# Cross attention on one core: maxima in the layout of the scores, scores eight units behind them

## The chip, the cores and the metric

One Trainium2 chip, one of its NeuronCores. The metric is the device time of one execution in microseconds, as the median of a few runs. Engines: TensorE (PE; PEld is its weight load), VectorE (DVE), ScalarE (ACT), GpSimd (POOL) and SyncE (SP), which here only issues DMAs.

## The reference

Four transformer blocks work on x of 32 batches, 100 tokens and 128 channels, with a context of 1444 tokens per batch. Blocks 0, 1 and 3 have a cross attention with 16 heads of 8 channels (block 2 has an attention of its own kind and a mixture of experts). Cut to what matters:

```python
kv = ctx @ W_kv + b_kv                      # ctx: 32 x 1444 x 128; in blocks 1 and 3 (counted from 0) its layer norm
k, v = split(kv)                            # 16 heads of 8
s = einsum('bqhd,bkhd->bhqk', q, k) / sqrt(8)
attn = softmax(s, axis=-1)                  # over 1444 keys
out = einsum('bhqk,bkhd->bqhd', attn, v)    # 100 queries
```

Block 3 also scales and shifts the normed context per batch ("modulated").

## The kernel before, in words

The kernel is a row of stages that each go over all 32 batches. The helper `cross_attend` writes three of them: cross0 (raw context), cross1 and cross3 (`normed=True`). A stage is a loop over periods b. Each engine has its own program, and they meet on semaphores. A period does four things for different batches:

- prep for p = b + 2: project keys and values of the context, split queries and keys into three bf16 parts each, and pack them by DMA into `qx` and `kx` (three slots each, by p mod 3). Six products of parts (`TERMS`) stand for one f32 product. Two heads of a pair sit in partitions 0 to 63 and 64 to 127 (`SLOT`). SyncE issues 2 DMAs of zeros (L844), 12 of query parts (L848) and 12 of key parts (L855); each key DMA moves 64 rows of 1444 elements onto 8 partitions. All count on `packed_in`. GpSimd splits the queries (helper lines L497, L498, L492, L493) once the previous packing has landed, and then the keys (L492, L493), for which ScalarE has written the first part (L1092) and VectorE the rest (L1126).
- nxt for n = b + 1: 24 units of maxima. Unit u takes one pair of heads and a third of the keys: two matmuls (L1025) with the queries as weights, so that the result is 100 queries by 482 keys for each head, and one VectorE maximum over keys (L1178).
- now for b: the maxima become a shift. VectorE reduces them (L1163), TensorE turns them (L975), VectorE casts them (L1171), and two DMAs (L836) put them into the first `MROWS` rows of each slot of `qx`, where the ones in `kx` add them to the scores. Then 24 units of scores: unit u takes 121 keys and four pairs, four matmuls (L1004) with keys as weights and 200 columns (queries of both heads, block-diagonal in `qx`). ScalarE takes the exponential of 121 x 800 (L1107). `values` (L1038) multiplies with v and ones and adds up in one PSUM bank, which VectorE finishes (L517 to L525) after the next shift.
- load for b + 3: the next context, issued by GpSimd (L893; for normed stages tokens at L886 and L888), whose statistics VectorE makes between the maxima and GpSimd applies (L905 to L918).

PSUM has eight banks. Scores and maxima share three slots of two banks and alternate; one bank is for the shift, one for the sums. At the head of a period TensorE does all of prep and the turned shift, and only then the units: scores(u), maxima(u), and after each odd u two units of values.

## Time and profile before

| | |
|---|---|
| median of 3 runs | 7076.38 us (7055.99 to 7077.07) |
| the profiled execution | 7069.1 us, span 7067.4 us |
| granted TensorE clock, mean | 0.807 of full speed |
| TensorE busy | 5197.8 us (74%) |
| VectorE busy | 4330.0 us (61%) |
| ScalarE busy | 2950.5 us (42%) |
| GpSimd busy | 1524.4 us (22%) |

Busy times are unions of the intervals of an engine's instructions. Matmuls in different parts of the array run side by side, so the mean of one says less than the busy time of a group. In the timeline a row may stand for several merged instructions (xN); its duration is then that of all, and the bracket tells how long the engine had been idle and what ended it. SPq is the queue of SyncE: its rows are the issue of DMAs, not their landing.

### The profile page before, as it was taken

Reading aid. Unit: us, or ns where it says so; the run is one execution under the profiler, and the core shown is the slowest. Engines: PE = TensorE matmul, PEld = TensorE weight load, DVE = VectorE, ACT = ScalarE, POOL = GpSimd, SP = SyncE. Lnnn points to the kernel's source line nnn. Section 1 sums busy time; section 2 is a strip of 40 time slices with the busy share of each in tenths; the row PEclk is TensorE's granted clock in tenths of the full one; section 3 lists DMA queues with packets and bytes.
Section 4 is the critical chain, followed back from the end, with each engine's and each line's share of the span. In section 5 each row is a group of like instructions: output and inputs, shape, how many; then the busy total and the mean of one; then the engine's idle time right before and its main releaser. Section 6 shows DMA issues by size and latency. Waiting matters only on the chain. (4 is left out here: it accounts for less than half of the span.)

```text
span 7067.4 us, 127283 instructions
## 1 busy us (share of the span) xinstructions
PE 5197.8 (74%) x42256; PEld 3061.9 (43%) x42256; DVE 4330.0 (61%) x7955; ACT 2950.5 (42%) x4202; POOL 1524.4 (22%) x1808
## 2 busy tenths in 40 slices
PE   3654889989854553888888886466685688888887
PEld 2322555555532331544544453255453355444554
DVE  2645778888822554877777783222224577777785
ACT  1221555555532120555555553233221355555554
POOL 1102111111101103333333320000001433333330
PEclk6556999999976555989999997577776799999998
DMA  1202333333300202333333330033200333333331
GB/s 29 39 9 58 72 77 77 78 74 78 62 4 2 43 16 39 74 66 68 70 68 65 69 61 4 14 101 97 69 0 1 74 67 68 71 68 72 67 69 34
DMA packets 326351, 384.51 MB, mean 54 GB/s; under 512 B 164788, under 2 KB 231860, under 8 KB 325592
## 3 DMA queue, kind: packets, MB, share of 16 engines
q1 hardware_dynamic: 301784, 306.28, 21.9%
q0 software_dynamic: 24064, 71.14, 4.3%
q8 instruction: 362, 5.93, 0.4%
q14 instruction: 141, 1.16, 0.1%
HBM read 126.14 MB, written 1.64 MB: 18 GB/s over the span
## 5 line engine op out<-in xcount | busy, mean ns | idle before, releaser
L1178 DVE TENSOR_REDUCE cross_block_max<-cross_psum 100x2 f32<-100x964 f32 x2304 | 2596.5, 1153 | 679.6 <-PE cross_psum L1025 672.0
L1107 ACT ACTIVATE cross_prob<-cross_psum 121x800 f32<-121x800 f32 (+1 forms) x2304 | 1915.1, 838 | 1387.6 <-PE cross_psum L1004 1378.5
L1004 PE MATMUL cross_psum<-cross_q_packed,cross_k_packed 128*121 128x200 bf16 (+1 forms) x9216 | 1359.2, 274 | 350.4 <-DMA cross_q_packed<-cross_shift_rows 271.5
L1004 PEld LDWEIGHTS cross_psum<-cross_q_packed,cross_k_packed 128*121 128x121 bf16 (+1 forms) x9216 | 889.1, 142 | 998.9 <-issue 548.8
L1025 PE MATMUL cross_psum<-cross_k_packed,cross_q_packed 64*100 64x482 bf16 x4608 | 1001.8, 432 | 162.8 <-ACT cross_v_and_ones L1098 45.4
L1038 PE MATMUL cross_psum<-cross_prob,cross_v_and_ones 121*32 121x200 f32 x18432 | 1032.0, 346 | 0.5 <-ACT cross_prob L1107 0.5
L1038 PEld LDWEIGHTS cross_psum<-cross_prob,cross_v_and_ones 121*32 121x32 f32 x18432 | 499.9, 111 | 344.4 <-issue 229.8
L1025 PEld LDWEIGHTS cross_psum<-cross_k_packed,cross_q_packed 64*100 64x100 bf16 x4608 | 290.4, 123 | 557.1 <-ACT cross_prob L1107 229.0
L905 POOL TENSOR_TENSOR cross_rstd<-cross_var_eps,cross_minus_half 121x12 f32<-121x12 f32 x64 | 147.1, 2298 | 1126.6 <-DVE cross_var_eps L1151 1126.6
L961 PE MATMUL cross_psum<-cross_ctx_channels,cross_w 128*128 128x484 f32 (+1 forms) x576 | 316.2, 676 | 72.0 <-DMA cross_ctx_channels<-in_ctx_t 39.9
L493 POOL TENSOR_TENSOR cross_k_part<-cross_k_rest,cross_k_part 128x484 bf16<-128x484 f32 (+1 forms) x288 | 315.6, 1096 | 52.6 <-POOL cross_k_part L492 52.6
L1092 ACT ACTIVATE cross_k_part<-cross_psum,bias_columns 128x484 bf16<-128x484 f32 (+1 forms) x288 | 186.4, 661 | 317.7 <-PE cross_psum L961 160.8
L693 ACT ACTIVATE self_prob<-self_psum 100x800 f32<-100x800 f32 x128 | 105.4, 836 | 458.4 <-PE self_psum L664 458.4
L968 PEld LDWEIGHTS cross_psum<-cross_w,cross_ctx_channels 128*121 128x121 f32 (+1 forms) x2304 | 268.3, 185 | 45.5 <-issue 45.5
L1308 PE MATMUL attend_psum<-attend_prob_turned,attend_ctx_tokens 121*128 121x100 f32 (+1 forms) x768 | 170.0, 419 | 157.0 <-DMA attend_ctx_tokens<-in_ctx_n 157.0
L1126 DVE SCALAR_TENSOR_TENSOR cross_k_rest<-cross_psum,bias_columns,cross_k_part 128x484 f32<-128x484 f32 (+1 forms) x288 | 194.4, 714 | 145.7 <-ACT cross_k_part L1092 143.5
L949 PE MATMUL cross_psum<-constants,cross_ctx_tokens 121*128 121x121 f32 (+1 forms) x768 | 119.5, 315 | 219.2 <-POOL cross_ctx_tokens L918 126.9
L497 POOL CAST cross_q_part<-q_channels 128x100 bf16 (+1 forms) x96 | 26.0, 271 | 1161.5 <-DMA cross_k_packed<-cross_k_part 1161.5
L968 PE MATMUL cross_psum<-cross_w,cross_ctx_channels 128*121 128x128 f32 (+1 forms) x2304 | 268.8, 274 | 0.0
L644 PE MATMUL self_psum<-self_k_packed,self_q_packed 128*100 128x100 bf16 x1024 | 118.5, 292 | 166.5 <-DVE self_minus_max L703 84.3
L1308 PEld LDWEIGHTS attend_psum<-attend_prob_turned,attend_ctx_tokens 121*128 121x128 f32 (+1 forms) x768 | 162.3, 325 | 162.3 <-issue 156.5
L1377 DVE COPY attn_channels<-attend_psum 128x100 f32 (+1 forms) x32 | 8.4, 261 | 328.3 <-PE attend_psum L1308 328.3
(210 smaller groups left out, 5631.5 us busy)
## 6 DMA issues: line engine op xcount, KB each, us to landing
cross_k_packed<-cross_k_part SPq DMA_DIRECT2D x1152, 180.5 KB
cross_ctx_tokens<-in_ctx_n POOLq DMA_DIRECT2D x64, 665.5 KB, 7.8
cross_ctx_channels<-in_ctx_t POOLq DMA_DIRECT2D x32, 722.0 KB, 4.6
attend_ctx_channels<-in_ctx_t SPq DMA_DIRECT2D x32, 722.0 KB, 7.6
attend_ctx_tokens<-in_ctx_n SPq DMA_DIRECT2D x32, 665.5 KB
cross_q_packed<-cross_q_part SPq DMA_DIRECT2D x1152, 12.5 KB
self_q_packed<-self_q_part SPq DMA_DIRECT2D x192, 50.0 KB
self_k_packed<-self_k_part SPq DMA_DIRECT2D x192, 50.0 KB
```

Of the source, the lines that this page charges most:

```text
L493: link(pool.tensor_tensor(parts[2], rest, parts[1], ALU.subtract))
L905: pool.tensor_tensor(rstd[:, :], ve[:, :], half[:, :], ALU.pow).then_inc(rstd_ready, 1)
L961: pe.matmul(ps[:, 2 * t + 1, 0:kn], W[:, 0:P], xt[:, k0:k0 + kn], start=True, stop=True).then_inc(k_ps, 1)
L968: mm = pe.matmul(ps[0:kn, 2 * t, (c % 4) * P:(c % 4 + 1) * P], xt[:, k0:k0 + kn], W[:, P:2 * P], start=True, stop=True)
L1004: mm = pe.matmul(flat[0:kn, base + 200 * i:base + 200 * (i + 1)], kx[r][:, pr, k0:k0 + kn], qx[r][:, pr, :], start=True, stop=True)
L1025: mm = pe.matmul(ps[0:TOK, 2 * slot_of_m(u) + a, 0:MAXK], qx[rn][rows, pr, a * TOK:(a + 1) * TOK], kx[rn][rows, pr, k0:k0 + MAXK], start=T ...
L1038: mm = pe.matmul(ps[32 * j:32 * j + 32, SUM, half_ * 2 * TOK:(half_ + 1) * 2 * TOK], v[r][0:kn, c0:c0 + 32], prob[0:kn, u % RING, j * 2 * ...
L1092: act.activation(kp[0][:, k0:k0 + kn], ps[:, 2 * t + 1, 0:kn], ACT.Identity, bias=col(bk)).then_inc(k1_ready, 1)
L1107: act.activation(prob[0:kn, u % RING, :], flat[0:kn, base:base + 2 * GT], ACT.Exp, scale=ISQ).then_inc(prob_ready, 1)
L1126: dve.scalar_tensor_tensor(krest[:, k0:k0 + kn], ps[:, 2 * t + 1, 0:kn], col(bk), kp[0][:, k0:k0 + kn], ALU.add, ALU.subtract).then_inc(re ...
L1178: dve.tensor_reduce(bmax[:, 2 * u:2 * u + 2], ps[0:TOK, 2 * slot_of_m(u):2 * slot_of_m(u) + 2, 0:MAXK], AX.X, ALU.max).then_inc(max_done, 1)
L1308: mm = pe.matmul(ps[:, 6, 0:TOK], xn[0:rows_of[c], c, :], probT[0:rows_of[c], c, :], start=(c == 0), stop=(c == CHUNKS - 1))
```

## The change

- Keys are taken in 12 chunks of 128 (was 121), the last being the last 128 tokens of the context, so that it overlaps the one before; `tail` and zeros in v keep the doubled tokens from counting twice. `kx` and `kp` rows have 1536 elements.
- Maxima have the layout of the scores: eight matmuls per unit with 64 x 128 keys as weights and 100 queries moving, for four pairs and both heads. VectorE takes the maximum over blocks of 32 keys on 32 x 32 transposed blocks (`apply_transpose`), 128 x 800 to 128 x 25. A second reduction over chunks gives `cmax`, TensorE turns it at unit 1, VectorE reduces again, and the shift goes by one DMA into a DRAM tensor `mflat` and by four DMAs from there into `qx`.
- Scores are eight matmuls per unit of the same shape; `qx` is no longer block-diagonal. They run eight units (`LATE`) behind the maxima: unit u of period b is scores unit u - 8 of batch b, or, for u < 8, unit u + 16 of batch b - 1. There is one more period for what is left over.
- Maxima use banks 0 to 3 in two halves. Banks 4 to 6 are a ring, taken in the order of `RING` by the turned maxima, the transposes T, the projections K and V and the two halves of each unit's scores. The exponential is taken in two halves.
- Prep is no longer at the head: T at units 3 to 5, K at units 6 to 8 (3 to 5 where the context isn't normed), V at units 11 to 13.
- ScalarE writes the keys as f32, and GpSimd makes all three parts: 12 operations instead of 6 (`NKPART`).
- In each unit TensorE issues scores first, then maxima, then values.

```diff
@@ sizes
-            MAXK = CTX // 3 + 1
-            NQPART, NKPART = 4, 6
-            WORK, SUM = 6, 7
+            KW = CHUNKS * P
+            TAIL0 = CTX - P
+            TBLK = 4 * P
+            NQPART, NKPART = 4, 12
+            BANK0, NRING, SUM = 4, 3, 7
+            PROBS = 4
+            LATE = 8
+            TURN_AT = 1
+            T_AT = (3, 4, 5) if normed else ()
+            K_AT = (6, 7, 8) if normed else (3, 4, 5)
+            V_AT = (11, 12, 13)
@@ SyncE
-                                sp.wait_ge(shift_ready, at(b + 1))
+                                sp.wait_ge(shift_chain, at((b + 1) * NSHIFT))
+                                sp.wait_ge(shift_in, at(b * 64))
+                                sp.dma_start(mflat.rearrange("h (r i) -> r h i", i=32), mparts[:, :, :]).then_inc(flat_in, 16)
+                                sp.wait_ge(flat_in, at((b + 1) * 16))
                                 for a in range(2):
-                                    sp.dma_start(qx[r][a * SLOT:a * SLOT + MROWS, :, a * TOK:(a + 1) * TOK],
-                                                 mrows[a * m:(a + 1) * m, :]).then_inc(shift_in, 16)
+                                    for f in range(NHALF):
+                                        g0 = (NHALF * f + a) * GT
+                                        sp.dma_start(qx[r][a * SLOT:a * SLOT + MROWS, COLT * f:COLT * (f + 1), :],
+                                                     mflat[:, g0:g0 + GT].rearrange("h (p q) -> h p q", q=TOK)).then_inc(shift_in, 16)
                             if prep:
                                 sp.wait_ge(score_ps, at(b * NU))
                                 sp.wait_ge(qparts_ready, at((p + 1) * NQPART))
...
-                                sp.wait_ge(k1_ready, at((p + 1) * 3))
                                 sp.wait_ge(kparts_ready, at((p + 1) * NKPART))
@@ GpSimd
+                                    pool.wait_ge(k_ready, at(p * 3 + t + 1))
+                                    split(pool, klink, krest[:, k], [part[:, k] for part in kp], krest[:, k])
@@ TensorE
+                            def maxima(u):
+                                if u == 0:
+                                    pe.wait_ge(packed_in, at((n + 1) * NPACK))
+                                pe.wait_ge(max_done, at(n * NU + u - 1))
+                                k0 = u // 2 * P
+                                base = u % 2 * 1024 + 112
+                                for i in range(8):
+                                    pr, a = 4 * (u % 2) + i // 2, i % 2
+                                    rows = slice(a * SLOT, (a + 1) * SLOT)
+                                    o = base + a * GT + i // 2 * TOK
+                                    mm = pe.matmul(flat[:, o:o + TOK], kx[rn][rows, pr, k0:k0 + P], qx[rn][rows, pr, :],
+                                                   start=True, stop=True, tile_position=(a * SLOT, 0))
+                                mm.then_inc(max_ps, 1)
...
+                            def scores(u):
+                                us, rs = (u - LATE, r) if u >= LATE else (u - LATE + NU, (r + 2) % 3)
+                                if us == 0:
+                                    pe.wait_ge(shift_in, at((b + 1) * 64))
+                                bank_empty("S", u, 0, b)
+                                bank_empty("S", u, 1, b)
+                                k0 = us // 2 * P
+                                for i in range(8):
+                                    pr, a = 4 * (us % 2) + i // 2, i % 2
+                                    rows = slice(a * SLOT, (a + 1) * SLOT)
+                                    mm = pe.matmul(ps[:, bank_of("S", u, a, r), i // 2 * TOK:(i // 2 + 1) * TOK],
+                                                   kx[rs][rows, pr, k0:k0 + P], qx[rs][rows, pr, :],
+                                                   start=True, stop=True, tile_position=(a * SLOT, 0))
+                                mm.then_inc(score_ps, 1)
...
                             for u in range(NU):
-                                if now:
+                                if now and u == TURN_AT:
+                                    turn_maxima(u)
+                                if prep and u in T_AT:
+                                    turn(u, T_AT.index(u))
+                                if prep and u in K_AT:
+                                    project_k(u, K_AT.index(u))
+                                if prep and u in V_AT:
+                                    project_v(u, V_AT.index(u))
+                                if exists("S", u, b):
                                     scores(u)
                                 if nxt:
                                     maxima(u)
@@ ScalarE
-                                    act.activation(prob[0:kn, u % RING, :], flat[0:kn, base:base + 2 * GT], ACT.Exp,
+                                act.wait_ge(score_ps, at(g + 1))
+                                act.wait_ge(pv_done, at(g - PROBS + 1))
+                                for a in range(2):
+                                    act.activation(prob[:, k % PROBS, a, :], ps[:, bank_of("S", u, a, r), 0:GT], ACT.Exp,
                                                    scale=ISQ).then_inc(prob_ready, 1)
@@ VectorE
-                                    dve.tensor_reduce(bmax[:, 2 * u:2 * u + 2],
-                                                      ps[0:TOK, 2 * slot_of_m(u):2 * slot_of_m(u) + 2, 0:MAXK],
-                                                      AX.X, ALU.max).then_inc(max_done, 1)
+                                    dve.tensor_reduce(bmax[:, u, :], flat[:, base:base + 2 * GT].rearrange("p (k i) -> p k i", i=32),
+                                                      AX.X, ALU.max, apply_transpose=True).then_inc(max_done, 1)
```

## Rows read from the trace of the kernel before

**Rows 1.** The page, part 1: engine, busy us, share, instructions.
```profile
PE 5197.8 (74%) x42256; PEld 3061.9 (43%) x42256; DVE 4330.0 (61%) x7955; ACT 2950.5 (42%) x4202; POOL 1524.4 (22%) x1808
```

**Rows 2.** Line L1163 in cross0, cross1, cross3: ns min/median/max, first and last start.
```profile
L1163 DVE TENSOR_REDUCE cross_minus_max<-cross_block_max x32: 202/203/205, 661.7 to 1951.9; 100x16 f32<-100x48 f32 x32
...
L1163 DVE TENSOR_REDUCE cross_minus_max<-cross_block_max x32: 202/203/205, 2829.8 to 4254.9; 100x16 f32<-100x48 f32 x32
...
L1163 DVE TENSOR_REDUCE cross_minus_max<-cross_block_max x32: 202/203/205, 5573.7 to 6985.9; 100x16 f32<-100x48 f32 x32
```

**Rows 3.** Timeline of TensorE, one pair of units in cross0: start us, us.
```profile
1309.63 0.56 PE L1004 MATMUL cross_psum<-cross_q_packed,cross_k_packed 128*121 128x200 bf16 x4
1310.11 0.41 PE L1025 MATMUL cross_psum<-cross_k_packed,cross_q_packed 64*100 64x482 bf16 x2
...
1311.45 0.89 PE L1038 MATMUL cross_psum<-cross_prob,cross_v_and_ones 121*32 121x200 f32 x16
1312.27 0.30 PE L1004 MATMUL cross_psum<-cross_q_packed,cross_k_packed 128*121 128x200 bf16 x1
```

**Rows 4.** Timeline of GpSimd and SyncE's queue, one period of cross0.
```profile
1378.77 0.27 POOL L497 CAST cross_q_part<-q_channels 128x100 bf16 x1 [26.99 <-DMA cross_k_packed<-cross_k_part]
...
1380.35 0.44 POOL L493 TENSOR_TENSOR cross_q_part<-cross_q_rest,cross_q_part 128x100 bf16<-128x100 f32 x1 [0.18 <-POOL cross_q_part L492]
...
1382.72 1.31 SPq L844 DMA_DIRECT2D cross_q_packed<-cross_zeros  x2
...
1392.29 9.39 SPq L855 DMA_DIRECT2D cross_k_packed<-cross_k_part  x12
...
1418.53 0.27 POOL L497 CAST cross_q_part<-q_channels 128x100 bf16 x1 [29.53 <-DMA cross_k_packed<-cross_k_part]
```

**Rows 5.** Who waited for whom in cross0 (600 to 2040 us): total, times, longest.
```profile
ACT cross_k_part L1092 <- DMA cross_k_packed<-cross_k_part: 122.9, 17, 35.1
```

**Rows 6.** Timeline of cross0's prologue: first packing and its landing.
```profile
605.19 9.44 SPq L855 DMA_DIRECT2D cross_k_packed<-cross_k_part  x12
...
631.87 0.27 POOL L497 CAST cross_q_part<-q_channels 128x100 bf16<-128x100 f32 x1 [26.77 <-DMA cross_k_packed<-cross_k_part]
```

**Rows 7.** Stretches: length, PE, PEld, DVE, ACT, POOL busy (x), PEclk, DMA share, GB/s.
```profile
612.00:618.00 6.00, 0.00 (x0) 0.00 (x0) 0.00 (x0) 0.00 (x0) 0.00 (x0) 0.73 0.52 88
...
333.00:336.00 3.00, 2.38 (x24) 1.59 (x24) 2.61 (x6) 1.91 (x2) 0.00 (x0) 0.50 0.20 41
...
3718.00:3724.00 6.00, 5.84 (x18) 3.77 (x18) 1.59 (x4) 2.38 (x4) 1.97 (x2) 0.50 0.03 6
...
1382.00:1387.00 5.00, 2.90 (x18) 1.48 (x18) 3.19 (x4) 2.20 (x4) 3.96 (x5) 0.92 0.49 157
...
3713.00:3718.00 5.00, 0.00 (x0) 0.14 (x1) 3.49 (x10) 0.00 (x0) 0.00 (x0) 0.95 0.02 5
```

**Rows 8.** Timeline of GpSimd: the split of one block of keys.
```profile
1382.74 0.60 POOL L492 CAST cross_k_part<-cross_k_rest 128x484 bf16<-128x484 f32 x1
...
1384.95 0.59 POOL L492 CAST cross_k_part<-cross_k_rest 128x484 bf16<-128x484 f32 x1 [0.33 <-POOL cross_k_part L493]
```

**Rows 9.** Timeline of TensorE in the self attention, within the stretch 333 to 336.
```profile
333.75 1.62 PE L644 MATMUL self_psum<-self_k_packed,self_q_packed 128*100 128x100 bf16 x16
```

**Rows 10.** Groups of instructions by line and shape: busy us, mean ns of one.
```profile
L1178 DVE TENSOR_REDUCE cross_block_max<-cross_psum 100x2 f32<-100x964 f32 x2304 | 2596.5, 1153 | 679.6 <-PE cross_psum L1025 672.0
L1107 ACT ACTIVATE cross_prob<-cross_psum 121x800 f32<-121x800 f32 x2112 | 1756.5, 838 | 1297.1 <-PE cross_psum L1004 1288.3
...
L1092 ACT ACTIVATE cross_k_part<-cross_psum,bias_columns 128x484 bf16<-128x484 f32 x192 | 125.3, 663 | 300.8 <-PE cross_psum L961 152.7 <-DMA cross_k_packed<-cross_k_part 148.0
L703 DVE TENSOR_REDUCE self_minus_max<-self_psum 100x4 f32<-100x400 f32 x256 | 124.6, 562 | 69.4 <-PE self_psum L644 61.3 <-DVE attn_channels L525 8.1
...
L1341 ACT ACTIVATE attend_prob_turned<-attend_psum 121x400 f32<-121x400 f32 x64 | 29.7, 503 | 312.7 <-PE attend_psum L1299 312.7
```

More of the change, by code:

```diff
@@ L873, in period, with load_tokens @@
-                        def period(b, r, now, nxt, prep, load):
-                            p, t_ = b + 2, b + 3
+                        pool.wait_ge(v_set, OPEN + 3)
+                        for s in range(3):
+                            pool.memset(v[s][0:P - (CTX - (CHUNKS - 1) * P), (CHUNKS - 1) * VC:], 0.0).then_inc(prepared, 1)
+                        def load_tokens(t):
+                            pool.wait_ge(xnT_ps, at(t * 3))
+                            pool.sem_inc(passed, 1)
+                            pool.dma_start(xn[:, 0:CHUNKS - 1, :],
+                                           ctx_n[t, 0:(CHUNKS - 1) * P, :].rearrange("(c p) d -> p c d", p=P)).then_inc(ctx_in, 16)
+                            pool.dma_start(xn[:, CHUNKS - 1, :], ctx_n[t, TAIL0:CTX, :]).then_inc(ctx_in, 16)
@@ L875, in period @@
+                        def period(b, r, prev, now, nxt, prep, load):
+                            p = b + 2
                             if prep:
@@ L915, in period @@
[L915 to L922 removed]
+                                normalise(b + 3)
+                            elif load:
+                                load_channels(b + 3)
@@ L924, in _ @@
+                        run(Body(pool, period))
                     @block.tensor
@@ L929, in period @@
+                        def period(b, r, prev, now, nxt, prep, load):
                             n, p = b + 1, b + 2
                             rn = (r + 1) % 3
[L932 to L941 removed]
@@ new lines, in turn, with project_k @@
+                            def turn(u, t):
+                                bank_empty("T", u, t, b)
+                                pe.wait_ge(xn_ready, at(p * 3 + t + 1))
+                                bank = bank_of("T", u, t, r)
+                                for c in range(4):
+                                    tr = pe.transpose(ps[:, bank, c * P:(c + 1) * P], xn[:, 4 * t + c, :], ident)
+                                tr.then_inc(xnT_ps, 1)
+                            def project_k(u, t):
+                                bank_empty("K", u, t, b)
+                                if normed:
+                                    pe.wait_ge(xt_ready, at(p * 3 + t + 1))
+                                elif t == 0:
+                                    pe.wait_ge(ctx_in, loads_before + (p + 1) * NCTX)
+                                pe.matmul(ps[:, bank_of("K", u, t, r), :], W[:, 0:P], xt[:, t * TBLK:(t + 1) * TBLK],
+                                          start=True, stop=True).then_inc(k_ps, 1)
@@ new lines, in project_v @@
+                            def project_v(u, t):
+                                bank_empty("V", u, t, b)
+                                bank = bank_of("V", u, t, r)
+                                for c in range(4):
+                                    k0 = (4 * t + c) * P
+                                    mm = pe.matmul(ps[:, bank, c * P:(c + 1) * P], xt[:, k0:k0 + P], W[:, P:2 * P], start=True, stop=True)
+                                mm.then_inc(v_ps, 1)
+                            def scores(u):
[12 more added lines that the diff above has]
+                                mm.then_inc(score_ps, 1)
@@ new lines, in period @@
+                            for u in range(NU):
+                                if prep and u in T_AT:
+                                    channels(u, T_AT.index(u))
+                                if prep and u in K_AT:
+                                    keys(u, K_AT.index(u))
+                                if prep and u in V_AT:
+                                    values_in(u, V_AT.index(u))
+                                if exists("S", u, b):
+                                    exponentials(u)
@@ L1185, in _ @@
-                        sums(NB - 1)
+                        run(Body(dve, period))
         def pre2():
@@ L1719, in layout @@
         "rows": np.concatenate(rows)[None, :],
-        "const": cat(np.eye(P, dtype=np.float32), own.astype(np.float32)),
+        "const": cat(np.eye(P, dtype=np.float32), own.astype(np.float32), last.astype(np.float32)),
     }
```

473 lines of the change are left out of this document (203 added, 270 removed).

## The prediction

> **What bounds the kernel now.** I read the page first, then the reductions that close a batch, then the timeline of one batch engine by engine, then SyncE's and GpSimd's queues. The page gives TensorE 74% and VectorE 61% of the span [rows 1]. Neither is near full, so the order of waits matters more than either sum. The three cross stages hold most of the span: the reduction at L1163 runs once per batch, and its first and last starts give periods of (1951.9 - 661.7)/31 = 41.6 us in cross0, 46.0 in cross1 and 45.6 in cross3 [rows 2].
>
> A period has 24 units, one pair of which takes 1312.27 - 1309.63 = 2.64 us when nothing disturbs it [rows 3]. 24 units are then 31.7 us. The other 10 to 14 us are the head: shift chain, sums of the last batch, and the projections of batch b+2. The change spreads that head over the units, and looks like a gain of up to 10 us per period.
>
> The queues tell of a second loop. GpSimd splits the queries only when the keys of the last batch have landed; SyncE then issues 2 + 12 DMAs for the queries and 12 for the keys [rows 4]. In the period shown the landing is at 1378.77, the first key DMA at 1392.29, and the next landing at 1418.53: 26.2 us for the twelve key DMAs and 39.8 for the loop. The period there is about 41, so in cross0 this loop already nearly sets the pace, and ScalarE loses 122.9 us waiting for it before its key copies [rows 5]. In the prologue, where no unit runs, the same twelve DMAs take 631.87 - 605.19 = 26.7 us [rows 6]. Nothing else on the chip slows them: the DMA share meanwhile is 0.52 [rows 7].
>
> **The change part by part.** I follow a period of the new kernel from S, the moment maxima(0) may start. That is the landing of the previous period's packing (packed_in), since maxima for batch b+1 need the packing made in period b-1. In the old kernel these maxima came behind the head, 10 us after the period began; now only scores(0) is ahead of them. The period is therefore at least the time from S to the next landing. Two branches lead there.
>
> *DMAs.* The key rows grow from 1444 to 1536 elements, 2888 to 3072 bytes. The twelve key DMAs cost 26.2 us if rows are what is paid for, 26.7 x 1.064 = 28.4 if bytes are; I take the middle, 27.5. The 14 query DMAs keep count and rows: from the first to the first key DMA 1392.29 - 1382.72 = 9.6 us [rows 4]. The shift now goes out as one DMA to DRAM, a wait, and four DMAs instead of two. No row has a round trip through DRAM. Bounds: 2 us, and 8. From S the shift is ready at about 5 us and needed at scores(8) at about 13.5, so up to 8 us is hidden; I take nothing. If it went over, TensorE would stall at scores(8), behind both branches below.
>
> *GpSimd.* Keys are now split from f32 in four operations per block instead of two. A pair (cast, subtract) and its waits take 1384.95 - 1382.74 = 2.21 us for 484 columns [rows 8], so 2.32 for 512, and six pairs 13.9; less the last wait 13.7, before three pairs. VectorE loses its three key subtractions and ScalarE writes f32 instead. In cross0 it stays hidden behind the query DMAs, in the other stages it does not (below).
>
> *TensorE.* scores and maxima become eight matmuls of 64 rows and 100 columns each, instead of four of 200 and two of 482. Nearest row: 16 matmuls of 100 columns with weights of their own take 1.62 us at clock 0.50, so about 0.09 each, and 0.045 at full clock [rows 7, 9]. Eight are 0.35 us (0.6 until the last has ended); side by side in row groups could halve it, and 0.1 each would make 0.8. Values stay: 0.82 for two units [rows 3].
>
> *ScalarE.* The exponentials come in halves: 0.50 each by the row of 400 elements, 1.0 per unit instead of 0.84 [rows 10]. The three score banks let scores(u+1) start when the first half of unit u is done: 0.6 + 0.5 + 0.2 of waits = 1.3 us. With a projection between, it waits for both halves: 0.66 + 1.0 + 0.2 = 1.86. A pair of plain units is 1.3 + 0.45 + 0.35 + 0.82 = 2.92.
>
> *VectorE.* The maxima are 128x800 in place of 100x964. The slope between 400 and 964 columns, (1153 - 562)/564 = 1.05 ns, gives 0.98 us [rows 10]. That the reduction is done on transposed blocks has no row: I bound it by 0.98 and by twice that, and take 0.98. Per period that is 23.5 us for the maxima, and by my estimate some 5 for the shift and the sums and 5 for the statistics: about 34. It bounds nothing.
>
> *Clock.* If the packing is late, TensorE idles 10 us or more before S. After the 5 us without a matmul at 3713 to 3718 the next 6 us ran at 0.50, that is 1.2 GHz, though busy [rows 7]. I take the first 5 to 6 us from S at half speed.
>
> So from S: maxima(0) 0.7; unit 1 with the transposed maxima and two values 0.15 + 0.7 + 0.7 + 1.64 = 3.2; unit 2 1.4; that is 5.3. Units 3 to 5 carry projections: 2.05, 1.86, 2.05, together 11.3.
>
> Branch of the queries (cross0): unit 6 1.3, scores(7) 0.6, so the last scores of the old batch end at 13.2, and only then may SyncE overwrite its queries (score_ps at b x 24). In the old kernel this wait was met at once. 13.2 + 9.6 + 27.5 = 50.3. The next context is loaded by GpSimd just as the keys are packed, no longer ahead of them: a window of 5 us with that load has a DMA share of 0.49 [rows 7], so 2.4 us of every engine. X = 52.7. (The branch of the keys is earlier: 7.4 + 13.7 = 21 against 22.8.)
>
> Branch of the keys (cross1, cross3): T blocks take units 3 to 5, keys units 6 to 8. K(6) is out of PSUM at 11.3 + 0.5 + 0.66 + 0.2 = 12.7; 12.7 + 13.7 + 0.3 + 27.5 = 54.2. The token load ends before.
>
> Unblocked, 24 units with their projections are 12 x 2.92 + 0.6 x 6 (or 9) = 39 to 40 us, so the packing is last by 13.
>
> *Sum.* Of a stage from its first landing: before, 30 us + 31 periods + 34; after, 8 later (longer split and DMAs), 46 for the first short period, 30 X, then 83 for two periods without a packing to wait for and eight left-over units. Difference 30 (X - P) + 73 - P. cross0: 30 x 11.1 + 31 = 364. cross1: 30 x 8.2 + 27 = 273. cross3: 30 x 8.6 + 27 = 285. Together 922. The profiled execution took 7069 (span 7067.4); 7069 + 922 = 7991. The median of the runs is 7 above it: 7998, rounded 8000.
>
> Here the Trainium skill speaks against me. DMA: Bandwidth & Descriptors, section "How a descriptor splits into AXI transactions", says that a descriptor goes in pieces of 256 B, and one that does not start on such a boundary pays for bytes it doesn't use. By it 2888 B rows cost about 12 pieces and 3072 B rows, if the tile itself is aligned, 12: the twelve DMAs stay at 26.7 and the sum is 90 x 0.8 = 72 us less. No row of this trace has 3072 B rows.
>
> **The rivals.**
>
> 1. *The packing gets cheap, and the kernel is faster.* Its place is the landing that releases maxima(0). Against it stand three measured landings of 26.2 to 26.8 us with quite different work beside them, one with none. For it: the rows become even in size, which nothing here has tried. It decides when the twelve DMAs take less than 41.6 - 22.8 = 18.8 us in cross0, and 46 - 26.7 = 19.3 in the others. If they took 10, the units would bound at 39 and 41: 30 x (-2.6 - 5 - 4.6) = -366, about 6710.
> The Trainium skill, DMA: Bandwidth & Descriptors, section "Anatomy of one DMA — SWDGE (gpsimd) path", fits a DMA with 2.0 us plus bytes over 436 GB/s. By it 2.36 MB in one stream is 7.4 us, an estimate from that page, and this rival would be the forecast; the old 2.2 MB took 26.2 in the trace where that fit gives 7.1, and the measurement decides.
>
> 2. *The transposed reduction takes two passes.* 24 x 1.95 + 10 = 57 us for VectorE in the normed stages, just past the packing, and scores(7) late by 3 in cross0: X = 55.7 and 57.2. 30 x (14.1 + 11.2 + 11.6) + 85 = 1192, about 8270. For it only that no row shows the operation.
>
> 3. *The packing binds, but early units are quick.* No clock loss, units of 1.25, DMAs at 26.2, the context load free: X = 10.5 + 9.6 + 26.2 = 46.3 and 10 + 13.7 + 26.5 = 50.2. 30 x (4.7 + 4.2 + 4.6) + 85 = 490: 7570. Likely in part, hardly in all.
>
> 4. *It balances out.* The floor of the loop speaks against it: query split 2.0 [rows 4], key split 13.7, DMAs 26.2, together 41.9 even with keys that are ready at once. That is cross0's period now; the others could gain 4 at most.
>
> **How the numbers follow.** The forecast with its bounds (7650 to 8250) 0.78; rival 2 0.08; rival 3 beyond those bounds 0.06; rival 1 0.05; rival 4 0.03. The range reaches from well inside rival 3 to rival 2: 7620 to 8270. Faster by over 0.3% (about what a measurement of this kernel can tell from no change): 0.05. Within: 0.03. Slower: 0.92.
>
> **What would show it.** Right: periods of 52 to 55 us in all three stages; in each one idle stretch of TensorE of 10 us or more at maxima(0), released by the DMA cross_k_packed<-cross_k_part; clock 0.5 for some us behind it; the first query DMA 13 us after that landing; 26 to 28 us from the first key DMA to the landing; VectorE's reductions at 0.98 us. Wrong: key DMAs that land in under 19 us; GpSimd not waiting for them; reductions near 2 us; TensorE's longest wait at scores(8) for the shift. The forecast is most exposed to the length of the key DMAs, of which each microsecond is worth 90.

## The result and the profile after

The changed kernel takes 7940.74 us in the median of 4 runs (7925.29 to 7947.68); the kernel before, run beside it, took 7070.91 (7055.99 to 7077.07). The ratio is 1.123, with a 95% interval of 1.120 to 1.126: slower by 870 us. The profiled execution has a span of 7946.0 us, 878.6 more than before.

First the page's part 1 of the changed kernel: engine, busy us, share, instructions.

```profile
PE 4707.8 (59%) x65296; PEld 2908.4 (37%) x65296; DVE 3911.6 (49%) x7508; ACT 3066.9 (39%) x6506; POOL 2071.1 (26%) x2487
```

Every engine is a smaller share of the span than in [rows 1] except GpSimd, and TensorE and VectorE have less work in absolute terms too (490 and 418 us less). The kernel got slower while its two busiest engines got work taken away, so for them the added time is waiting.

The groups by line and shape name it. Behind the bars: busy us, mean ns of one, then the engine's idle time ahead of the group and what ended most of it.

```profile
L1193 DVE TRANSPOSE_TENSOR_REDUCE cross_block_max<-cross_psum 128x25 f32<-128x800 f32 x2304 | 2292.3, 1007 | 2113.3 <-PE cross_psum L1006 2096.4 <-issue 1.2 <-DVE cross_chunk_max L1185 0.9
L1140 ACT ACTIVATE cross_prob<-cross_psum 128x400 f32<-128x400 f32 x4608 | 2064.5, 501 | 2043.0 <-PE cross_psum L1050 1918.2 <-issue 82.5
L1006 PE MATMUL cross_psum<-cross_q_packed,cross_k_packed 64*128 64x100 bf16 x18432 | 877.6, 219 | 1371.2 <-DMA cross_k_packed<-cross_k_part 1256.1 <-DVE cross_block_max L1193 76.6 <-issue 38.0
L1115 ACT ACTIVATE cross_k_rest<-cross_psum,bias_columns 128x512 f32<-128x512 f32 x288 | 197.9, 687 | 346.6 <-PE cross_psum L1029 316.4 <-DVE cross_k_packed L1160 30.2
```

VectorE waits for TensorE's maxima, and TensorE waits 1256.1 us ahead of the maxima for one thing, the DMA of the packed keys. The transposed reduction takes 1007 ns and the half exponential 501.

The turned maxima (L1013) run once per batch, just behind maxima(0). These are the first 31 of each cross stage (ns min/median/max, first and last start):

```profile
L1013 PE MATMUL cross_psum<-constants,cross_chunk_max x31: 472/472/477, 683.0 to 2208.4; 128*128 128x128 f32 x31
...
L1013 PE MATMUL cross_psum<-constants,cross_chunk_max x31: 448/472/478, 3161.9 to 4782.7; 128*128 128x128 f32 x31
...
L1013 PE MATMUL cross_psum<-constants,cross_chunk_max x31: 472/472/478, 6185.5 to 7801.5; 128*128 128x128 f32 x31
```

A period is 1525.4/30 = 50.8 us in cross0, 54.0 in cross1 and 53.9 in cross3, against 41.6, 46.0 and 45.6 in [rows 2]. Here is one period of cross0, in the timeline of TensorE's waits, GpSimd and SyncE's queue:

```profile
1402.59 0.52 PE L1006 MATMUL cross_psum<-cross_q_packed,cross_k_packed 64*128 64x100 bf16 x8 [17.35 <-DMA cross_k_packed<-cross_k_part]
1402.72 0.27 POOL L499 CAST cross_q_part<-q_channels 128x100 bf16 x1 [28.46 <-DMA cross_k_packed<-cross_k_part]
1406.06 0.30 SPq L867 DMA_DIRECT2D cross_shift_flat<-cross_shift_parts  x1
1407.37 1.12 SPq L872 DMA_DIRECT2D cross_q_packed<-cross_shift_flat  x4
1414.94 1.30 SPq L880 DMA_DIRECT2D cross_q_packed<-cross_zeros  x2
...
1424.38 8.55 SPq L889 DMA_DIRECT2D cross_k_packed<-cross_k_part  x12
1425.01 0.55 POOL L918 DMA_DIRECT2D cross_ctx_channels<-in_ctx_t  x1 [3.23 <-PE cross_psum L1037]
...
1452.26 0.27 POOL L499 CAST cross_q_part<-q_channels 128x100 bf16 x1 [26.12 <-DMA cross_k_packed<-cross_k_part]
```

From the landing at 1402.72 (S) it is 12.2 us to the first query DMA, 9.4 more to the first key DMA and 27.9 to the next landing: 49.5. In [rows 4] the first of these terms was 3.9. A single period scatters by some us, so means of a stage, here and below, are over its 28 periods behind the first three: in cross0 the three terms are 12.4, 9.6 and 28.9. And one period of cross1:

```profile
3974.92 0.52 PE L1006 MATMUL cross_psum<-cross_q_packed,cross_k_packed 64*128 64x100 bf16 x8 [15.20 <-DMA cross_k_packed<-cross_k_part]
3975.05 0.27 POOL L499 CAST cross_q_part<-q_channels 128x100 bf16 x1 [8.60 <-DMA cross_k_packed<-cross_k_part]
...
3987.14 0.61 POOL L499 CAST cross_k_part<-cross_k_rest 128x512 bf16<-128x512 f32 x1 [0.94 <-ACT cross_k_rest L1115]
...
3998.70 1.15 POOL L495 TENSOR_TENSOR cross_k_part<-cross_k_rest,cross_k_part 128x512 bf16<-128x512 f32 x1 [0.18 <-POOL cross_k_part L494]
3999.94 9.22 SPq L889 DMA_DIRECT2D cross_k_packed<-cross_k_part  x12
...
4029.29 0.27 POOL L499 CAST cross_q_part<-q_channels 128x100 bf16 x1 [8.85 <-DMA cross_k_packed<-cross_k_part]
```

12.1 us to the first key split, 12.7 of splitting, 0.1, and 29.3 to the landing: 54.2. In the mean the packing takes 29.2 us in cross1 and 29.0 in cross3. The stretches around it (length, then PE, PEld, DVE, ACT, POOL busy, PEclk, DMA share, GB/s):

```profile
3975.00:3981.00 6.00, 6.00 (x85) 3.86 (x89) 3.82 (x7) 2.74 (x7) 1.28 (x4) 0.51 0.03 4
3981.00:3990.00 9.00, 8.17 (x126) 4.29 (x118) 4.84 (x5) 6.17 (x14) 4.10 (x5) 1.00 0.36 90
...
4010.00:4025.00 15.00, 3.45 (x82) 2.06 (x80) 5.04 (x9) 3.62 (x9) 8.66 (x8) 0.67 0.53 109
```

After the idle stretch TensorE runs six microseconds at 1.2 GHz, then at 2.4. In the later part of the packing the DMA share is 0.53.

### The profile page after: what moved, and what is told of

The parts are those of the page before. It is cut to its first block and busy times, and to the rows that moved or that the text cites. A ratio compares the mean times of both kernels' runs of the same rounds, so it can differ in the third digit from the quotient of the medians.

```text
span 7946.0 us, 181852 instructions
## 1 busy us (share of the span) xinstructions
PE 4707.8 (59%) x65296; PEld 2908.4 (37%) x65296; DVE 3911.6 (49%) x7508; ACT 3066.9 (39%) x6506; POOL 2071.1 (26%) x2487
## 5 line engine op out<-in xcount | busy, mean ns | idle before, releaser
L1193 DVE TRANSPOSE_TENSOR_REDUCE cross_block_max<-cross_psum 128x25 f32<-128x800 f32 x2304 | 2292.3, 1007 | 2113.3 <-PE cross_psum L1006 2096.4
L1140 ACT ACTIVATE cross_prob<-cross_psum 128x400 f32<-128x400 f32 x4608 | 2064.5, 501 | 2043.0 <-PE cross_psum L1050 1918.2
L1006 PE MATMUL cross_psum<-cross_q_packed,cross_k_packed 64*128 64x100 bf16 x18432 | 877.6, 219 | 1371.2 <-DMA cross_k_packed<-cross_k_part 1256.1
L1062 PE MATMUL cross_psum<-cross_prob,cross_v_and_ones 128*32 128x200 f32 x18432 | 1150.6, 371 | 87.8 <-issue 46.6
L1050 PE MATMUL cross_psum<-cross_q_packed,cross_k_packed 64*128 64x100 bf16 x18432 | 883.2, 219 | 496.6 <-ACT cross_prob L1140 318.8
L1006 PEld LDWEIGHTS cross_psum<-cross_q_packed,cross_k_packed 64*128 64x128 bf16 x18432 | 583.8, 102 | 1449.7 <-issue 1044.5
L1050 PEld LDWEIGHTS cross_psum<-cross_q_packed,cross_k_packed 64*128 64x128 bf16 x18432 | 515.4, 100 | 1242.2 <-ACT cross_prob L1140 833.0
L1062 PEld LDWEIGHTS cross_psum<-cross_prob,cross_v_and_ones 128*32 128x32 f32 x18432 | 517.8, 117 | 334.0 <-issue 102.5
L1029 PE MATMUL cross_psum<-cross_ctx_channels,cross_w 128*128 128x512 f32 x576 | 362.8, 715 | 72.3 <-ACT cross_k_rest L1115 41.0
L1037 PE MATMUL cross_psum<-cross_w,cross_ctx_channels 128*128 128x128 f32 x2304 | 338.5, 291 | 27.3 <-ACT cross_v_and_ones L1119 27.3
L495 POOL TENSOR_TENSOR cross_k_part<-cross_k_rest,cross_k_part 128x512 bf16<-128x512 f32 x288 | 333.1, 1157 | 53.1 <-POOL cross_k_part L494 53.1
L500 POOL TENSOR_TENSOR cross_k_rest<-cross_k_rest,cross_k_part 128x512 f32<-128x512 f32 x288 | 333.1, 1157 | 52.2 <-POOL cross_k_part L499 52.2
```

Of the source, the lines that this page charges most:

```text
L495: link(pool.tensor_tensor(parts[2], rest, parts[1], ALU.subtract))
L500: link(pool.tensor_tensor(rest, value, parts[0], ALU.subtract))
L1006: mm = pe.matmul(flat[:, o:o + TOK], kx[rn][rows, pr, k0:k0 + P], qx[rn][rows, pr, :], start=True, stop=True, tile_position=(a * SLOT, 0))
L1029: pe.matmul(ps[:, bank_of("K", u, t, r), :], W[:, 0:P], xt[:, t * TBLK:(t + 1) * TBLK], start=True, stop=True).then_inc(k_ps, 1)
L1037: mm = pe.matmul(ps[:, bank, c * P:(c + 1) * P], xt[:, k0:k0 + P], W[:, P:2 * P], start=True, stop=True)
L1050: mm = pe.matmul(ps[:, bank_of("S", u, a, r), i // 2 * TOK:(i // 2 + 1) * TOK], kx[rs][rows, pr, k0:k0 + P], qx[rs][rows, pr, :], start=Tr ...
```

## The experiments

The question was which parts of the loop from S to the next landing hold the time, and what the packing is limited by. The kernel before ran beside each group of runs, at 7065.56 to 7086.51 us. One planned run, e2, has no time: with a lag of twelve units (`LATE` = 12, expected at 8380 us) the program's waits lock up and it never ends. Which waits close the circle was not traced.

**e1: no key DMAs.** The twelve DMAs of L889 are gone.

> The new kernel without the twelve key DMAs of each batch (kx keeps its ones, so the scores are wrong); queries are still packed, and NPACK counts only them. Theory (the landing of the packing sets the period): periods fall from 50.4 (cross0) and 53.9 (cross1, cross3) to what 24 units with their projections need, which I put at 39.5 and 41 from the rows; 7941 - 30 x 10.9 - 60 x 12.9 = 6840. TensorE's long wait at maxima(0) is gone and its granted clock is back at 1.0 in the stages. Rival U (the units themselves, 16 short matmuls and two half exponentials each, are the bound): within 1% of 7941.

Measured: 6516.27 us, ratio 0.921 (0.919 to 0.923), clock 0.814. Its closing reductions in cross0:

```profile
L1181 DVE TENSOR_REDUCE cross_chunk_max<-cross_block_max x32: 1215/1219/1228, 635.9 to 1736.8; 128x50 f32<-128x600 f32 x32
```

35.5 us a period in cross0, and 39.6 and 40.0 in the others. Those twelve DMAs are worth 1424 us; without them the new order of units is quicker than the old kernel, which was not run without its own. The time fell 320 below the theory's figure, in part because the units of cross0 are quicker than I had summed (39.5). The granted clock is 0.814, where the changed kernel has 0.747.

**e7 and e3: the branch of the queries, longer and shorter.** One edit moves the unit at which the old scores end.

```diff
-            LATE = 8
+            LATE = 10        # e7
+            LATE = 4         # e3
```

> LATE = 10 instead of 8. The scores of the old batch end two units later. Packing theory: cross0's query branch is last and moves by one pair of units, 2.2 us; in the normed stages it goes from 13.6 + 9.4 = 23.0 to 26.5 behind the landing and passes the key branch (24.9), 1.6 us. 30 x 2.2 + 60 x 1.6 = 162: 8100. Rival S (the shift is late at scores(8)) or U (the units bound): no change or faster.

Measured: 8086.7 us, 1.145 (1.143 to 1.147). Two units cost 146 us, within 14 us of what was expected; the first query DMA stood 13.8 to 15.3 us behind S in cross0 and mostly at 16.5 in the normed stages. The periods grew by 1.9 us in cross0 and by 1.3 and 1.6 in the others, where 2.2 and 1.6 were expected.

> LATE = 4 instead of 8, nothing else. Theory: in cross0 the query DMAs start after unit 3, and the key branch (first keys out at 6.3, split 12.8: 19.1 us after the landing) takes over from the 21.7 now: 2.5 us less per period, 75 in all: 7865. Normed stages stay, their key branch is last already. Rival S: the shift lands 8 us after the release and would be needed at 6 to 7 us, so slower by up to 2 us per period, 8130.

Measured: 7928.76 us, 1.120 (1.118 to 1.122): 12 us less than the change, where 76 were expected. One period of its cross0:

```profile
1400.27 0.27 POOL L499 CAST cross_q_part<-q_channels 128x100 bf16 x1 [21.21 <-DMA cross_k_packed<-cross_k_part]
...
1406.34 1.30 SPq L880 DMA_DIRECT2D cross_q_packed<-cross_zeros  x2
...
1418.76 9.33 SPq L889 DMA_DIRECT2D cross_k_packed<-cross_k_part  x12
1428.17 0.55 POOL L918 DMA_DIRECT2D cross_ctx_channels<-in_ctx_t  x1 [9.51 <-PE cross_psum L1037]
...
1449.14 0.27 POOL L499 CAST cross_q_part<-q_channels 128x100 bf16 x1 [19.85 <-DMA cross_k_packed<-cross_k_part]
```

The query DMAs start at 6.1 instead of 12.2, and the key DMAs at 18.5 instead of 21.7, now held by GpSimd's key split, which in the changed kernel ended 2.6 us ahead of the other branch. But they land after 30.4 us. In the mean of cross0 the key DMAs start 2.0 us sooner behind S than in the changed kernel and take 30.8 us instead of 28.9, so what is won at the start is given back at the landing. The context load, which started with the packing, now starts 9.4 us into it; that this is what lengthens the packing was not tried by itself.

**e8: keys earlier in the normed stages.**

```diff
-            T_AT = (3, 4, 5) if normed else ()
-            K_AT = (6, 7, 8) if normed else (3, 4, 5)
+            T_AT = (0, 2, 3) if normed else ()
+            K_AT = (4, 5, 6) if normed else (3, 4, 5)
```

> In the normed stages T at units 0, 2, 3 instead of 3, 4, 5 and K at units 4, 5, 6 instead of 6, 7, 8; cross0 stays. The key branch (first keys at 12.1, 24.9 at its end) comes 3 us earlier, until the query branch at 23.0 is last: 1.9 us less in 60 periods, 114: 7830. Rival U: no change.

Measured: 7870.64 us, 1.114 (1.112 to 1.116), 70 us less. The key DMAs start at 23.9 us behind S in cross1 and 24.3 in cross3 instead of 24.9, in the mean; now the query branch (14.3 and 14.6, and 9.4 of issuing) holds them. In the changed kernel that branch was ready at 13.5 + 9.4 = 22.9, 2 us ahead of the keys; with the projections at earlier units it ends about 1 us later.

**e4 and e5: key DMAs on two queues.** In e4 GpSimd issues the last three products of each slot, in e5 all of slot 1.

```diff
                                 for a in range(2):
-                                    for j in range(TERMS):
+                                    for j in range(3):        # e4, SyncE; GpSimd takes 3 to 5
-                                for a in range(2):
+                                for a in range(1):            # e5, SyncE; GpSimd takes a = 1
```

> Six of the twelve key DMAs of each batch (the last three products of each slot) are issued by GpSimd behind its split, on its own queue and semaphore. If the 28 us of the packing are the limit of the DMA engines that SyncE's DMAs run on (share 0.52 of 16), and GpSimd's queue takes others, the packing takes about half, 15 to 20 us with GpSimd's issues: periods of 40 and 43, total 7000 to 7100. If the limit is in the partitions written or read, the landing stays at 27 to 29 us and the total within 1.5% of 7941.

Measured: 8024.52 us, 1.134 (1.132 to 1.136): slower than the change.

```profile
3976.00:3981.00 5.00, 3.77 (x95) 2.27 (x88) 5.00 (x19) 3.46 (x9) 0.00 (x0) 1.00 0.99 106
...
3985.00:3997.00 12.00, 4.84 (x73) 2.66 (x72) 4.27 (x4) 2.69 (x6) 5.66 (x6) 0.64 0.50 76
```

This packing starts at 3970.42. From 5.6 us into it all 16 engines are busy to 0.99 and move 106 GB/s. The changed kernel at about the same place of its packing (which starts at 3999.94) has a share of 0.55 and 69 GB/s, and it is only later in the packing that it reaches the 109 shown above:

```profile
4005.00:4010.00 5.00, 3.94 (x98) 2.48 (x100) 5.00 (x20) 3.51 (x8) 0.00 (x0) 1.00 0.55 69
```

So two queues do move more at first, but where one queue speeds up they fall back to 76 GB/s at half the engines. In the mean of the normed stages the packing takes 30.1 us from the first key DMA to the landing instead of 29.1. Sixteen engines at work did not shorten it: the number of engines alone is not the limit.

> As the run before with six key DMAs on GpSimd's queue, but split otherwise: SyncE packs partitions 0 to 63 of kx and GpSimd partitions 64 to 127 (before, both queues worked on the same 64 partitions at a time). In that run the DMA share rose to 0.99 and the bytes per second did not, so what the transfers share is not an engine. Theory D (they share the way into or out of the 64 partitions in hand): each half takes its 13 to 14 us beside the other, the packing 14 to 17, periods are 39 in cross0 and 42 in the others, 7941 - 30 x 11.4 - 60 x 11.9 = 6890. Rival (one limit for all copies within SBUF, about 100 GB/s): 29 us as before, 8000.

Measured: 7771.19 us, 1.100 (1.098 to 1.102). From the first key DMA to the landing 27.1 and 27.2 us in the means of the normed stages instead of 29.2 and 29.0; cross0's period stays within 0.3 us. Over most of the packing of one period of cross0, with the context load beside it:

```profile
1043.00:1071.00 28.00, 16.44 (x328) 10.49 (x320) 16.30 (x18) 13.18 (x30) 5.61 (x9) 0.81 0.76 112
```

Both theories that I had put up fall. If the eight engines of one queue set the rate (e4), or the 64 partitions in hand (theory D, e5), two queues should have brought the packing to 14 to 20 us. With e5's split they took 7% off in the normed stages, which is near the rival, one limit for all such copies.

**e6: the two slots in turn, on one queue.**

```diff
-                                for a in range(2):
-                                    for j in range(TERMS):
+                                for j in range(TERMS):
+                                    for a in range(2):
```

> SyncE alone again, but its twelve key DMAs alternate between partitions 0 to 63 and 64 to 127 instead of six and six. Each DMA runs on 8 of 16 engines, which take their rows one behind the other, so at any moment most engines are in the same DMA. Theory D: little to gain, as one DMA is mostly in hand at a time; 1 to 3 us of 29 where engines run apart, 7941 - 90 x 2 = 7760. Without theory D: no change, within 0.5% of 7941.

Measured: 7851.48 us, 1.112 (1.110 to 1.114); 27.8 us per packing in the mean of the normed stages, and no gain in cross0 (29.2 us). Half of what was expected, for an exchange of two lines.

**e9: 2888 bytes of each row, same pitch.**

```diff
-                                        sp.dma_start(kx[rp][slot_rows(a, j), :, :],
-                                                     kp[K_PART[j]][a * SLOT:(a + 1) * SLOT, :]).then_inc(packed_in, 16)
+                                        sp.dma_start(kx[rp][slot_rows(a, j), :, 0:CTX],
+                                                     kp[K_PART[j]][a * SLOT:(a + 1) * SLOT, 0:CTX]).then_inc(packed_in, 16)
```

> The twelve key DMAs move only the first 1444 of the 1536 elements of each row (2888 instead of 3072 bytes); the rows keep their pitch of 3072 bytes in both tensors, and the last 92 columns of the packed keys keep ones, so the last chunk's scores are not those of the reference. The question is why the packing takes 28.7 to 29.2 us where it took 26.2 to 26.8 before the change. Theory A, the bytes of a row set it: back to 26.5 to 27.4 us, 1.8 to 2.7 us off each of some 90 periods, 7700 to 7780 us. Theory B, it is the pitch of 3072 bytes or the neighbours of the packing in the period: it stays at 29, and the time within 1% of 7941.

Measured: 7718.38 us, 1.090 (1.089 to 1.092), 222 less than the change, inside theory A's range. The packing takes 26.5, 27.0 and 26.7 us in the means of the three stages, 2.2 to 2.4 less than in the changed kernel.

**e10: six key DMAs.**

```diff
                                 for a in range(2):
-                                    for j in range(TERMS):
+                                    for j in range(3):
```

> Six of the twelve key DMAs are issued (three of the six products in each slot); the other rows of the packed keys keep ones, so scores are not those of the reference. If the packing's time is per byte and the packing is what releases maxima(0), it falls from 29 to 14.5 us, the loop to 37.5 us in cross0 and 39.5 in the others, which is just what the units need, and the time is 6516 (no key DMAs at all) plus at most 100: 6520 to 6650 us. If the time of the packing is mostly fixed (a latency, or a wait for the queue), it stays over 20 us and the time over 7100.

Measured: 7050.56 us, 0.996 (0.994 to 0.997). Far above 6520 to 6650: the packing takes 19.5 us in cross0 and 21.3 and 20.9 in the others in the mean, so it does not scale with the number of DMAs. The clean place to compare is cross1's first packing, where TensorE, VectorE and ScalarE stand still and no context is loaded. First the changed kernel, then e9, then e10:

```profile
3080.17 9.38 SPq L889 DMA_DIRECT2D cross_k_packed<-cross_k_part  x12
...
3109.04 0.27 POOL L499 CAST cross_q_part<-q_channels 128x100 bf16<-128x100 f32 x1 [19.55 <-DMA cross_k_packed<-cross_k_part]
```

```profile
3002.15 9.50 SPq L889 DMA_DIRECT2D cross_k_packed<-cross_k_part  x12
...
3028.82 0.27 POOL L499 CAST cross_q_part<-q_channels 128x100 bf16<-128x100 f32 x1 [17.34 <-DMA cross_k_packed<-cross_k_part]
```

```profile
2772.53 5.33 SPq L889 DMA_DIRECT2D cross_k_packed<-cross_k_part  x6
...
2791.04 0.27 POOL L499 CAST cross_q_part<-q_channels 128x100 bf16<-128x100 f32 x1 [9.18 <-DMA cross_k_packed<-cross_k_part]
```

Twelve full rows 28.9 us, twelve shorter ones 26.7, six full ones 18.5. So 6% fewer bytes save 8%, and 50% fewer bytes save 36%. The first figure is near the bytes, the second is not. (Cross0's first packing, which has the context load beside it, doesn't serve: with the same twelve DMAs it took 27.8 us in e8, 28.8 in e7, 30.1 in the changed kernel and 31.9 in e3.) The second figure fits the course of one packing. Here are the changed kernel at 3 to 9 and at 15 to 24 us into the packing above, and e10 at 2 to 11 us into its own:

```profile
3083.00:3089.00 6.00, 0.00 (x0) 0.00 (x0) 0.00 (x0) 0.00 (x0) 5.66 (x6) 0.50 0.53 70
3095.00:3104.00 9.00, 0.00 (x0) 0.00 (x0) 0.00 (x0) 0.00 (x0) 0.00 (x0) 0.50 0.52 111
```

```profile
2775.00:2784.00 9.00, 0.00 (x0) 0.00 (x0) 0.00 (x0) 0.00 (x0) 6.36 (x7) 0.50 0.53 73
```

At the same DMA share of 0.52 to 0.53 the rate is 70 GB/s at first and 111 later. With six DMAs the packing is over before the quick part has come. What makes the first part slow is open. It is so with GpSimd at work (here) and without (4005 to 4010 us, shown under e4), and in e6, with the slots in turn, too (80 GB/s or less at 3088 to 3094 us, 111 and more from 3097 on).

In e9 the packing in the stages takes about what it took in the old kernel, whose means are 26.6 to 27.0 us. So the row length accounts for the growth. By bytes alone 28.3 to 28.7 us would be expected of the changed kernel, and it takes 28.9 to 29.2; what the rest is, is not settled.

**e11, e12, e13: off the loop altogether.** The keys are transposed, projected and split one period earlier (units 16 to 21), with two sets of `kp`, and SyncE issues the key DMAs first and the query DMAs behind them, so that neither the split nor the 9.4 us of issuing query DMAs lies ahead of the key DMAs. All three also have three probability buffers instead of four (`PROBS`) and take the context's statistics at earlier units, so what each part is worth is not separated. The edit is shown as it is in e11.

```diff
-            T_AT = (3, 4, 5) if normed else ()
-            K_AT = (6, 7, 8) if normed else (3, 4, 5)
+            T_AT = (16, 17, 18) if normed else ()
+            K_AT = (19, 20, 21)
...
-                kp = [st.sb(f"k_part{i}", [P, KW], BF16) for i in range(3)]
+                kp = [[st.sb(f"k_part{s}{i}", [P, KW], BF16) for i in range(3)] for s in range(2)]
```

> The keys are prepared one period earlier: transposes and projections at units 16 to 21 of the period before, two sets of key parts, the key DMAs issued ahead of the query DMAs as soon as the old batch's last scores are done. LATE stays 8. This takes GpSimd's key split and the 9.4 us of issuing query DMAs off the loop, and leaves scores(7), 12.8 us, plus the key DMAs, 29, plus what the small query DMAs take behind them, 2 to 9: 44 to 51 us per period instead of 51 and 54. Theory (the loop runs through both branches and the packing): 7150 to 7600 us. Rival (the transfer rate of all packing DMAs together sets the pace, whatever their order): periods stay over 51 and the time within 2% of 7941.

Measured: 7419.74 us, 1.048 (1.046 to 1.050). Its periods are 46.7 us in cross0 and 47 in the others. TensorE's wait for the packing is down to 209.7 us; 169.3 more went to the next context, whose load it now meets at unit 19.

> As e11, with scores four units behind the maxima instead of eight, so that the old batch's last scores are done at about 6 us. Theory: 38 to 44 us per period, at the low end bound by the units; 6700 to 7050 us, below the kernel before the change (7070). Rival as in e11: no more than 2% below e11's time.

Measured: 7625.58 us, 1.077 (1.076 to 1.079). A clear miss, in the wrong direction. The end of one period's maxima and the first scores behind them:

```profile
1305.47 1.24 DVE L1194 TENSOR_REDUCE cross_chunk_max<-cross_block_max 128x50 f32<-128x600 f32 x1
...
1309.45 0.30 SPq L873 DMA_DIRECT2D cross_shift_flat<-cross_shift_parts  x1
...
1312.46 1.11 SPq L878 DMA_DIRECT2D cross_q_packed<-cross_shift_flat  x4
...
1314.97 0.51 PE L1059 MATMUL cross_psum<-cross_q_packed,cross_k_packed 64*128 64x100 bf16 x8 [3.53 <-DMA cross_q_packed<-cross_shift_flat]
```

From the closing reduction to the landed shift it is 9.5 us, 5.5 of them through DRAM, and four units don't cover them: TensorE waited 198.3 us for it, 89 times. This stall names 198 us and not all that the run lost; I have not traced the rest. Part of it may be the clock: from 1000 to 2000 us TensorE was granted 0.82 in e12 and 0.89 in e11. e3, with the same four units, had room because its packing was late anyway.

> As e11 (keys prepared a period earlier, key DMAs ahead of the query DMAs), with scores six units behind the maxima, the key DMAs alternating between the two slots as in e6, value projections at units 9 to 11 so that the next context is loaded 4 us sooner, and in cross0 the key projections at units 21 to 23, behind that load's landing (in e11 TensorE waited 169 us for it in all). e11's loop was 10.3 to 12.8 us to the first key DMA and 36 for all 26 packing DMAs, and the wait for the load in cross0. Theory: 3 us less on the first term, 1 on the second: 43 us per period, in cross0 perhaps 41; 7420 less 300 to 450 gives 6970 to 7120, level with the kernel before the change (7070). Rival: the shift's way through DRAM (from the last maxima to the landing 9.5 us in e12) is no longer covered by six units as it wasn't by four, and the time stays at 7420 or above.

Measured: 7211.08 us, 1.019 (1.016 to 1.022). Periods of 43.4 us in cross0 (its L1194 starts at 672.1 and ends at 2018.1, over 31) and 45.4 in the others; only 50.7 us are left of waiting for the packing ahead of maxima, and 5.4 us for the shift: six units cover it, against the rival. It is the best of the complete kernels tried, 730 us below the change, 90 above what I expected, and it still doesn't beat the kernel before.

## Why the prediction was right, and where its steps were off

The forecast was 8000 with slower at 0.92; the time is 7940.74, and the mechanism is the forecast's. Two of its signs missed: cross0's period is 50.8 us, under its 52 to 55, and the key DMAs take 29 us, over its 26 to 28. By its steps:

- *The packing releases maxima(0), once per batch.* As predicted: 95 waits, 1256.1 us, idle stretches of 15 to 17 us in the periods shown. e1 confirms it: without the key DMAs the kernel is faster than before. e7 and e9 moved the time as the loop says.
- *Branch of the queries* (13.2 + 9.6 + 27.5 + 2.4 = 52.7). The mean is 50.8, within 0.1 of the mean terms 12.4 + 9.6 + 28.9. scores(7) was sized 0.8 us too long, and key DMAs with the load beside them (27.5 + 2.4) 1.0 too long. Two errors offset each other in that last term: the key DMAs take 29.0 to 29.2 where no load is beside them, so the 27.5 was too small by about 1.6, and the load, put at 2.4, adds nothing that can be seen when it starts with the packing. e7 shows that the scores of the old batch are in this loop.
- *Branch of the keys* (12.7 + 13.7 + 0.3 + 27.5 = 54.2). The mean is 54.0, but two errors cancel: the split took 12.7 instead of 13.7 and its start 0.6 less, and **the mis-sized term is the twelve key DMAs in the normed stages: 29.0 to 29.2 instead of 27.5 us**, above even my upper bound of 28.4 from bytes. e9 gives the reason as far as it is known: the row length. At 60 periods these 1.6 us are about 100 us, hidden in the total by the shorter branches; that the total came within 60 us is in part luck.
- *The rule weighed against me.* The twelve DMAs did not stay at 26.7. In e9, with the same tiles and pitch, 2888 byte rows took 26.7 us and 3072 byte rows 28.9 in the same place. DMA: Bandwidth & Descriptors of the Trainium skill, section "How a descriptor splits into AXI transactions", splits an aligned row of either length into twelve pieces of at most 256 B, and its table also counts beats of 32 B. The traces speak against one price per piece, which was my reading; an estimate by that page's beats, 91 and 96 to a row, gives 5% more for the longer row, near the 8% measured.
- *The shift is hidden, at nothing.* True at eight units, and at six (e13). The DRAM trip, bounded by 2 and 8 us, took 5.5 in e12, and at four units it came out as a stall.
- *TensorE.* Eight matmuls take 0.35 us at 2.4 GHz, as taken, and 0.52 at 1.2, where I took 0.7; scores(7) is early by part of this. The clock stood at 0.51 in the six microseconds from S, as taken.
- *Units unblocked at 39 to 40 us.* Too long in cross0, 35.5; right in the others, 39.6 and 40.0 (e1). Little in the result hung on it but the margin.
- *Rival 2, two passes.* Out: 1007 ns. *Rival 1, cheap packing.* Out: the packing got dearer. Its place was right all the same: e1 shows that a cheap packing would have made the kernel faster, and by more than the 366 us I gave it (its sum also left out the 85 us for the ends of the stages that rivals 2 and 3 have; with them it is 281). *Rival 3, 46.3 and 50.2.* Not reached; its 26.2 us of DMAs is near what e9 has. *Rival 4.* Out.

The sum of 922 stands against 878.6. In the 30 blocked periods of each stage cross0 took 56 us less than predicted, cross1 5 and cross3 10; all the rest, the periods around them and the other stages, took 27 us more than I had set.

Four expectations after the result were wrong in kind, not in size: that one queue's engines limit the packing (e4), that the partitions in hand do (e5), that half of the DMAs take half of the time (e10), and that a lag of four units is quicker than eight once the keys are ready early (e12).

## What to carry to other kernels

Before an order of units is judged by how well it fills the engines, trace the loop that runs through the buffers: who must end before a slot may be written, and what lies between that and the next release. Here a lag of eight units covers a shift chain of 9.5 us, and the same eight units lie on the loop of the packing, which already nearly filled the period in cross0; e12 and e7 show the two sides of it. And a DMA that is near the bound should be timed at the row length it will have.

## What the runs showed of the hardware

- Copies within SBUF from 64 rows onto 8 partitions, twelve of 196608 bytes behind one another on one queue, took 28.9 to 29.2 us in the mean, some 81 GB/s. The rate was not even: 70 GB/s in the first part and 111 later, at a DMA share of 0.52 to 0.53. Two queues brought the share to 0.99 and the rate to 106 in the first part, but the packing took 30.1 us when they shared each slot's products and 27.1 to 27.2 when each had a slot (normed stages). Taking the slots in turn on one queue gave 27.8.
- In cross1's first packing twelve DMAs with rows of 3072 bytes took 28.9 us, with rows of 2888 bytes 26.7, and six with 3072 bytes 18.5.
- A maximum over 32 x 32 transposed blocks, 128 x 800 from PSUM, takes 1007 ns, by my slope about what an untransposed one would (980).
